# Six passes of a graph network kernel: loops with registers replaced by written-out passes, and biases laid out on 128 rows in DRAM

**Profile.** How to read it: one execution, slowest core, us unless ns; L and a number is a source line. 1 busy time by engine, 2 the same in 40 slices (tenths; PEclk the granted TensorE clock), 3 DMA queues, 4 the chain that set the end, 5 groups by cost and what they waited for, 6 DMA issues and landing times.

```text
span 551.4 us, 12273 instructions
## 1 busy us (share of the span) xinstructions
PE 531.8 (96%) x4064; PEld 506.4 (92%) x4064; DVE 496.3 (90%) x1223; ACT 414.5 (75%) x927; POOL 460.9 (84%) x574
## 2 busy tenths in 40 slices
PE   6799999999999999999999999999999999999984
PEld 6798999999999999999999999999999998999873
DVE  4998989999899888999989998998989988899887
ACT  5488788687876878677876978868787687965665
POOL 4899898989988999889989899898998889582454
PEclk9999999999999999999999999999999999999998
DMA  7644012350032301332104401224004210100004
GB/s 286 215 159 135 0 40 74 101 171 19 19 122 87 133 19 38 121 108 95 38 19 152 142 29 38 78 93 171 19 19 126 83 59 2 59 20 2 0 1 152
DMA packets 25222, 44.73 MB, mean 81 GB/s; under 512 B 3184, under 2 KB 3824, under 8 KB 25200
## 3 DMA queue, kind: packets, MB, share of 16 engines
q1 hardware_dynamic: 24912, 44.05, 24.6%
q10 hardware_dynamic: 288, 0.39, 0.2%
HBM read 36.05 MB, written 8.39 MB: 81 GB/s over the span
## 4 chain that ended last, share of the span: by engine, by line
PE 83%; DVE 11%; issue 2%; DMA 1%; POOL 1%; ACT 1%; SPq 0%; POOLq 0%; DVEq 0%
PE pair L291 37%; PE ring L281 13%; PE ring L283 12%; PE ring L282 12%; PE ring L360 2%; PE pair L282 2%; PE pair L281 2%; PE pair L283 2%; DVE stats_ L1222 2%; PE ring L384 1%; DVE ring L1304 1%; DMA xT_in<-xT_dram 1%; DVE nod_lo L1262 1%; DVE X L1310 1%; DVE X L1334 1%
## 5 line engine op out<-in xcount | busy, mean ns | idle before, releaser
L666 ACT ACTIVATE X<-X,nmr_,rstd_ 128x256 f32<-128x256 f32 x190 | 102.4, 592 | 47.5 <-POOL nmr_ L963 47.4
L946 POOL TENSOR_TENSOR rstd_<-powin_,minus_half 128x2 f32<-128x2 f32 (+1 forms) x124 | 99.3, 804 | 33.0 <-DVE nmean_ L1230 33.0
L1222 DVE BATCH_NORM_STATS2 stats_<-X 128x6 f32<-128x512 f32 x128 | 89.9, 707 | 1.2
L281 PE MATMUL ring<-adj_hi,nod_lo 128*128 128x256 f32 x256 | 73.4, 287 | 2.7 <-DVE nod_lo L1257 1.6
L281 PE MATMUL ring<-W_hi,fea_lo 128*128 128x256 f32 x256 | 72.4, 283 | 0.6
L283 PE MATMUL ring<-adj_hi,nod_hi 128*128 128x256 f32 x256 | 71.3, 278 | 0.0
L282 PE MATMUL ring<-adj_lo,nod_hi 128*128 128x256 f32 x256 | 71.3, 278 | 0.0
L282 PE MATMUL ring<-W_lo,fea_hi 128*128 128x256 f32 x256 | 71.1, 278 | 0.0
L283 PE MATMUL ring<-W_hi,fea_hi 128*128 128x256 f32 x256 | 71.1, 278 | 0.0
L583 ACT ACTIVATE fea_hi<-ring 128x512 fp32r<-128x512 f32 x96 | 56.6, 591 | 18.3 <-PE ring L283 12.4
L1214 DVE TENSOR_TENSOR fea_lo<-ring,fea_hi 128x512 fp32r<-128x512 f32 x96 | 63.9, 683 | 5.7 <-ACT fea_hi L583 5.6
(11 more groups left out here) (124 smaller groups left out, 1904.0 us busy)
## 6 DMA issues: line engine op xcount, KB each, us to landing
adj_in<-adjT_dram SPq DMA_DIRECT2D x64, 256.0 KB, 2.9
xT_in<-xT_dram SPq DMA_DIRECT2D x32, 256.0 KB, 3.6
X<-x_dram SPq DMA_DIRECT2D x32, 256.0 KB, 2.6
out_dram<-X SPq DMA_DIRECT2D x32, 256.0 KB, 2.0
P<-wk_dram SPq DMA_DIRECT2D x3, 256.0 KB, 3.7
P<-w_dram SPq DMA_DIRECT2D x2, 256.0 KB, 5.5
X<-bk_dram SPq DMA_DIRECT2D x3, 128.0 KB, 5.6
P<-w_dram ACTq DMA_DIRECT2D x1, 256.0 KB, 3.9
```

The lines of the kernel that those rows point to most:

```text
L281: mm(o, lhs(1, t, i), rhs(0, t), start=t == 0, stop=False)
L666: half = nc.scalar.activation(nodes(target)[:, t, :], nodes(source)[:, t, :], ACT.Identity, scale=rstd[l][g][:, t:t + 1], bias=nmr[l][g][: ...
L946: tt(rstd[l][g][:, 0:n], powin[l][g][:, 0:n], minus_half[:, 0:n], ALU.pow).then_inc(rstd_ready[l], 1)
L1222: nc.vector.bn_stats(stats[l][g][:, :], by_turns(x3(g, last) if l == 3 else X[l][g])).then_inc(st_ready[l], 1)
```

**Timings so far.**

| what | value |
|---|---|
| time, median of 3 (lowest to highest) | 553.63 us (552.85 to 553.96) |
| time of the profiled execution | 553.32 us |
| its span | 551.4 us |
| busy: PE, DVE, POOL, ACT | 531.8, 496.3, 460.9, 414.5 us |
| granted TensorE clock, mean | 0.996 of full speed |
| instruction loads, whole span (queues q8 and q14) | 22 packets, 0.28 MB |
| broadcast of `b0` (128 KB), issued at 1.6 us | lands after 5.4 us |
| broadcast of a part of `bk` (128 KB), median of 3 | lands after 5.6 us |
| load of `adj_in` (256 KB) within the passes, median | lands after 2.9 us |
| the add of `b0` to `x` (L1334), four times | 684, 685 (median), up to 1791 ns |

**Task.**

```python
def reference(x, adj, L0_gnn_W, L0_gnn_b, L1_gnn_kernel, L2_gnn_kernel, L2_gnn_bias, L3_gnn_Wv, ...):
    # L0: (adj @ (x @ W + b)) / adj.sum(-1)
    # L1: relu((adj @ x) @ kernel) * mask of rows of x that are not all zero
    # L2: relu(An @ x @ kernel + bias), An = D^-1/2 (adj + I) D^-1/2
    # L3: transition = A * exp(leaky_relu(sj + si + ab)), normalised by row;
    #     relu(sum over k < 3 of transition^k @ x @ Wk[k] + bk[k])
    x = _layernorm(x + _L0_gnn_ref(x, adj, L0_gnn_W, L0_gnn_b), axis=-1)
    x = _layernorm(x + _L1_gnn_ref(x, adj, L1_gnn_kernel), axis=-1)
    x = _layernorm(x + _L2_gnn_ref(x, adj, L2_gnn_kernel, L2_gnn_bias), axis=-1)
    x = _layernorm(x + _L3_gnn_ref(x, adj, L3_gnn_Wv, ..., L3_gnn_bk), axis=-1)
    return x
```

**Modification.** In all five engines' programs the loop becomes a Python loop, so that the six passes stand one after the other in the instruction stream with constants. The biases come from arrays with 128 equal rows, and the load of `b0` moves from ScalarE's queue to SyncE's, behind `adj` of slot 1 and ahead of `x` of slot 0.

```diff
             for g in range(SLOTS):
                 for load in (load_xT, load_adj):
                     load(g, 0, before=False)
+                if g == 1:
+                    sp.dma_start(b0_bc[:, :], b0).then_inc(b0_loaded, 16)
                 if g >= 1:
                     load_x(g - 1, 0, before=False)
...
-            sp.dma_start(ab_bc[:, :], ab.to_broadcast([P, 1])).then_inc(aw_loaded, 16)
+            sp.dma_start(ab_bc[:, :], ab).then_inc(aw_loaded, 16)
...
-            sp.dma_start(b2_bc[:, :], b2.to_broadcast([P, F])).then_inc(c_loaded, 16)
+            sp.dma_start(b2_bc[:, :], b2).then_inc(c_loaded, 16)
             for t in range(3):
-                sp.dma_start(bk_in[t], bk[:, t * F:(t + 1) * F].to_broadcast([P, F])).then_inc(c_loaded, 16)
+                sp.dma_start(bk_in[t], bk[t]).then_inc(c_loaded, 16)
...
-            with sp.Fori(0, GROUPS - 2) as k:
+            for k in range(GROUPS - 2):
                 iteration(k, 2)
...
-            with pe.Fori(0, GROUPS - 2) as k:
+            for k in range(GROUPS - 2):
                 iteration(k)
...
-            act.dma_start(b0_bc[:, :], b0.to_broadcast([P, F])).then_inc(b0_loaded, 16)
             act.wait_ge(w0_loaded, 16)
             copy(W0[0][:, :, :], W0_in).then_inc(w0_hi_ready, 1)
             first_iteration()
-            with act.Fori(0, GROUPS - 2) as k:
+            for k in range(GROUPS - 2):
                 iteration(k)
...
-            with pool.Fori(0, GROUPS - 2) as k:
+            for k in range(GROUPS - 2):
                 iteration(k)
...
-            with dve.Fori(0, GROUPS - 2) as k:
+            for k in range(GROUPS - 2):
                 iteration(k)
...
-        "ab": np.asarray(L3_gnn_ab).reshape(1, 1), "b0": np.asarray(L0_gnn_b).reshape(1, F),
-        "b2": np.asarray(L2_gnn_bias).reshape(1, F), "bk": np.asarray(L3_gnn_bk).reshape(1, 3 * F),
+        "ab": np.broadcast_to(np.asarray(L3_gnn_ab).reshape(1, 1), (P, 1)),
+        "b0": np.broadcast_to(np.asarray(L0_gnn_b).reshape(1, F), (P, F)),
+        "b2": np.broadcast_to(np.asarray(L2_gnn_bias).reshape(1, F), (P, F)),
+        "bk": np.broadcast_to(np.asarray(L3_gnn_bk).reshape(3, 1, F), (3, P, F)),
```

**Outcome.** Change in run time: -0.26%.

The kernel after takes 551.85 us (median of 16 runs, 551.21 to 552.95) where the kernel before takes 553.45 us in runs beside it: a ratio of 0.9974 (95% interval 0.9968 to 0.9981), that is 1.6 us or 0.26% faster. The profiled execution's span went from 551.4 to 549.7 us, 1.7 us less, so the two traces show the whole difference.

What follows compares the result with a forecast made beforehand. The prediction took TensorE to bound the six passes, so that mainly the start could move the end. From 553.6 us it took 1.0 us for the start and 0.2 us for the passes: 552.4 us, range 551.0 to 553.9.

Steps and rivals of the forecast that it cites:

- the hole in the transfer rate: Start, about 4.6 to 6.7 us: b0's broadcast slows loads, lacking 1.2 us; 128 rows in DRAM close it.
- about 1.0 us reaches the first pass: Start: most of the loads' gain, about 1.0 us, passes through VectorE to the first pass, and the passes hand it on.
- the first add of b0: VectorE at the start: the 1.79 us add, median 0.69 us, probably holds some 1.1 us of data wait, which it loses.
- the sum: Whole kernel: 553.6 - 1.0 (start) - 0.2 (passes) = 552.4 us.
- the written-out passes: Six passes: no cost counted for bringing in instructions, perhaps 0.2 us gained from dropping register work and branch.
- The strongest way to the other side: Five formerly repeated passes: late instruction fetch stalls PE about 0.5 us each, ending near 555.0 us; chance of slower 0.10.

**Why the prediction was right in its time, and where its steps fell.**

The forecast was 552.4 us (551.0 to 553.9), faster with a chance of 0.52; measured were 551.85 us against 553.45. The main cause is the layout of `b0`: the broadcast read one row of 1 KB for all 128 partitions and held up the loads of the first tiles. With the passes written out and that bias on 128 rows, and nothing else of the bias change, the kernel ran at 0.9970 (0.9955 to 0.9984) of the time before, as fast within the noise as the whole change (0.9974); with the passes written out alone it ran at 1.0005 (0.9989 to 1.0021). That the forecast came within 0.6 us is in part luck, as the steps show.

- **That the hole in the transfer rate (91 to 325 GB/s for six slices from 4.6 to 6.7 us, where 404 came before) is from the broadcast of b0, and closes with 128 rows in DRAM: right.** The second xT load, issued at 1.6 us, landed after 4.5 us instead of 6.0. `x` of slot 0, forecast 1.2 us earlier too, landed 0.8 us earlier, at about 8.2 us. Moving the broadcast to SyncE's queue without the rows gave 0.9992 (0.9984 to 1.0001), and the hole moved with it. The Trainium skill, "DMA: Bandwidth & Descriptors", section "Issuing engines are not separate DMA queues", says that transfers started by the scalar, sync or GpSimd engine run on the same 16 DMA engines and interleave. The traces agree: ScalarE's broadcast slowed SyncE's loads, which moved 0.07 MB between 5 and 6 us in the kernel before, and 0.22 MB with the same load still issued by ScalarE, from 128 rows.
- **That about 1.0 us reaches the first pass: mis-sized.** It was 1.9 us in the two traces (the long product near the start of the first pass at 57.33 us before and 55.40 us after). Kept to loops, the bias change alone showed 1.4 us.
- **That the first add of b0, 1.79 us long, holds some 1.1 us of waiting for data: wrong.** `x` had landed at 8.98 us, before the add began at 9.10 us. The add overlapped a GpSimd subtraction that had started 0.05 us earlier, and it ended 0.56 us after that one. After the change it starts 0.23 us ahead of the subtraction and takes 0.83 us. VectorE's next operation starts 10.81 - 8.96 = 1.85 us sooner: 0.89 us because the add starts sooner, and 0.96 us because it is shorter. In the six traces in which a GpSimd operation runs when the add starts, the add ends 0.55 to 0.56 us after that operation; with the broadcast moved to SyncE's queue alone none ran, and the add took 0.69 us. So half of the gain at this point comes from where the add falls among GpSimd's operations, which the sum had put down to data. The Trainium skill, "SBUF — State Buffer", section "Who interferes with whom", says that a VectorE instruction with two SBUF inputs contends with a GpSimd instruction that reads SBUF, and that the order of issue decides who blocks. The rows agree: the one that starts second is the one that is long, 1.79 us for VectorE before, 1.74 us for GpSimd after.
- **That the written-out passes cost nothing and bring perhaps 0.2 us: the sign was wrong, the size small.** Six passes took 392.72 us after and 392.42 us before. Written out alone they gave a ratio of 1.0005 (0.9989 to 1.0021). In the profiles, the fifth and sixth pass together take 131.07 us written out alone, 131.08 us in the kernel after, 130.69 us in the kernel before and 130.70 us with loops and the bias change. Some 0.2 us of it lies at one place: the same product of the fifth pass takes 4.36 to 4.42 us in all five traces with written-out passes, and 4.20 and 4.17 us in the two with loops. The times of whole runs don't resolve so little: with the bias change the kernel takes 551.84 us with loops and 551.85 us written out. Why it is these two passes is open: the trace puts no wait of PE in them down to anything. That the first pass, new to the instruction stream, was no slower than its repeats was a sound reading of the first four passes, and not of the last two.
- **The strongest way to the other side, PE stalling 0.5 us in each repeated pass for want of instructions: did not come.** The instruction loads grew from 0.28 to 0.73 MB, and the first four passes lost nothing.

The two errors in the sum, a gain at the start that was 0.9 us larger and passes that were 0.5 us dearer (0.2 us of gain expected, 0.3 us of cost measured), partly cancel, which is luck: the forecast gain of 1.2 us became 1.6 us.

**What to carry to other kernels.**

Look at the rate of the transfers in thin slices over the first microseconds, where every engine waits for tiles: a small constant read from one DRAM row for all partitions can hold up the large loads beside it, and 128 rows prepared in DRAM mended that here. The tensor engine was busy for 99.9% of a pass, and writing the loop out had nothing to shorten. A row that is longer than its siblings is not yet a wait: look first when its inputs landed, and what the engine beside it was doing.

**What the runs showed of the hardware.**

- **A row read 128 times over.** With the passes written out and one row of `b0`, a packet on the queue of `b0` kept a DMA engine busy for 247 ns on average between 5 and 6 us; from 16 rows it took 40 ns. In the trace of the kernel before the loads of that stretch are as slow (118 GB/s), but the packets are short (0.163 x 16 us / 48 = 54 ns) and the engines stand idle between them. Why the same slow transfer shows once as long packets and once as gaps, and what in the reading of one row is slow, no run here tells.
- **TensorE at half its pace, ahead of the clock's first record.** In the profiled execution with `b0` on 128 rows and still issued by ScalarE, the first products' matmuls of 256 columns follow one another 0.21 us apart from 6.97 to 10.6 us, and 0.12 us apart from 10.95 us on. 256 columns in 0.213 us are 1.2 columns per ns, which fits the lower of the clock's two levels (1.2 and 2.4 GHz). PE's timeline there (start, length, line, operation):

```profile
7.61 0.41 PE L282 MATMUL ring<-W_lo,xT_hi 128*128 128x256 f32 x1
...
8.25 0.41 PE L282 MATMUL ring<-W_lo,xT_hi 128*128 128x256 f32 x1
...
11.06 0.28 PE L281 MATMUL ring<-W_hi,xT_lo 128*128 128x256 f32 x1
11.18 0.28 PE L282 MATMUL ring<-W_lo,xT_hi 128*128 128x256 f32 x1
```

  Three steps lie between the starts of the first two rows (8.25 - 7.61 = 0.64 us), one between the last two. The windows of that stretch show a granted clock of 1.00, but the clock's record in this trace begins only at 10.84 us; a stretch without a record shows as 1.00. PE had stood idle for 0.58 us before the first of these matmuls. In each of the seven traces PE starts the same warm-up matmuls at 1.5 us, and its pace doubles about where the record begins: at 4.3, 4.5, 4.7, 5.8, 6.7, 6.9 and here 10.8 us. In the profile after the change the same matmuls are 0.12 us apart from 7.1 us on. There the first `pair` product, the one after these matmuls, began at 9.71 us, here at 11.58; the long product near the start of the first pass began at 55.40 us there, at 56.97 us here. What sets the time of the rise is not known; it may be a part of the spread among runs of one kernel.
